# Constant products between the units of the gated attention heads and ahead of their gate products

**Profiler page.** How to read it: one execution, slowest core, us unless ns; L and a number is a source line. 1 busy time by engine, 2 the same in 40 slices (tenths; PEclk the granted TensorE clock), 3 DMA queues, 4 the chain that set the end, 5 groups by cost and what they waited for, 6 DMA issues and landing times. The chain is left out here.

```text
span 2308.5 us, 27149 instructions
## 1 busy us (share of the span) xinstructions
PE 1747.0 (76%) x8708; PEld 1370.4 (59%) x8708; DVE 1110.7 (48%) x2611; ACT 658.9 (29%) x1144; POOL 580.0 (25%) x514
## 2 busy tenths in 40 slices
PE   5878877779934799999088888876198886449993
PEld 3646655569931577777067667675165665337772
DVE  1344344454443687887354646553544444361113
ACT  0212211246624433231053543521021112003330
POOL 0016343324410000000020203200066667113330
PEclk9888877869975799999588988975587888559997
DMA  3023000021122100000100000000223232301112
GB/s 70 1 59 104 0 8 8 8 72 55 54 68 72 44 1 1 1 1 0 54 1 1 0 0 0 0 3 2 64 74 93 80 123 86 25 9 35 37 37 82
DMA packets 82507, 82.80 MB, mean 36 GB/s; under 512 B 38273, under 2 KB 62551, under 8 KB 82168
## 3 DMA queue, kind: packets, MB, share of 16 engines
q1 hardware_dynamic: 73724, 65.38, 10.3%
q0 software_dynamic: 6912, 15.34, 2.3%
q10 hardware_dynamic: 1787, 1.02, 0.2%
HBM read 69.97 MB, written 11.75 MB: 35 GB/s over the span
## 5 line engine op out<-in xcount | busy, mean ns | idle before, releaser
L145 POOL TENSOR_TENSOR norm_rstd<-norm_var_eps,minus_half 114x4 f32<-114x4 f32 x34 | 36.5, 1075 | 677.4 <-DVE norm_var_eps L133 677.1
L536 POOL TENSOR_TENSOR kblock<-qkT,c_mask 128x228 f32<-128x228 f32 (+1 forms) x128 | 108.3, 880 | 308.8 <-DVE qkT L2419 214.1
L619 DVE TENSOR_REDUCE negmax<-psum 114x6 f32<-114x684 f32 x96 | 83.5, 869 | 152.2 <-PE psum L560 151.7
L578 PEld LDWEIGHTS psum<-vals,probsT 114*114 114x114 f32 x1152 | 133.3, 192 | 16.6 <-issue 6.9
L578 PE MATMUL psum<-vals,probsT 114*114 114x17 f32 (+1 forms) x1152 | 135.1, 263 | 7.9 <-ACT probsT L610 7.9
L601 ACT ACTIVATE probs<-probs 114x684 f32<-114x684 f32 x96 | 74.0, 771 | 210.0 <-DVE probs L623 210.0
L545 PE MATMUL psum<-c_ident 128*114 128x384 f32 x312 | 122.2, 517 | 2.1 <-DVE h L475 2.1
L2074 DVE TENSOR_TENSOR_SCAN state<-decay,drive 128x456 f32<-128x456 f32 x96 | 105.6, 1100 | 11.2 <-ACT decay L1977 11.1
L560 PE MATMUL psum<-kblock,qkT 128*114 128x228 f32 (+2 forms) x384 | 103.1, 416 | 9.9 <-ACT vals L2350 5.0
L570 PEld LDWEIGHTS psum<-c_ident,probs 114*114 114x114 f32 x576 | 69.0, 151 | 47.6 <-ACT probs L601 32.7
L570 PE MATMUL psum<-c_ident,probs 114*114 114x114 f32 x576 | 82.3, 285 | 17.9 <-ACT probs L601 14.6
(11 more groups left out here) (490 smaller groups left out, 4458.0 us busy)
## 6 DMA issues: line engine op xcount, KB each, us to landing
mix_staged<-i_w_dram SPq DMA_DIRECT2D x32, 288.0 KB, 2.9
plane_raw<-b_w_dram SPq DMA_DIRECT2D x16, 384.0 KB
mix_staged<-i_w_dram SPq DMA_DIRECT2D x16, 384.0 KB, 5.3
back<-rows_out SPq DMA_DIRECT2D x16, 342.0 KB
plane_raw<-b_w_dram SPq DMA_DIRECT2D x8, 576.0 KB
mixed<-i_w_dram SPq DMA_DIRECT2D x16, 288.0 KB
mixed<-i_w_dram SPq DMA_DIRECT2D x8, 384.0 KB
mix_staged<-i_w_dram SPq DMA_DIRECT2D x16, 192.0 KB, 3.1
```

The lines of the kernel that those rows point to most:

```text
L536: ins = pool.tensor_tensor(att.kblock[:, b, c, :, :], kT[:, c, cols(b)].unsqueeze(1).to_broadcast(shape), att.mask[:, :].unsqueeze(2).to_b ...
L578: mm = pe.matmul(att.context(u)[:, n, :], att.probsT[:, u % 2, n, :], att.vals[:, u // 2, u % 2 * UNIT_HEADS + n, :], start=True, stop=True)
L619: v.tensor_reduce(att.negmax[:, u % 2, :].rearrange("t (a n) -> t a n", a=2), att.pair(2 * (u % 2)), AX.X, ALU.max, negate=True)
```

**Old kernel.**

| what | value |
|---|---|
| median of three executions | 2307.16 us (2295.2 to 2319.18) |
| profiled execution, its time and span | 2310.39 us, 2308.5 us |
| TensorE busy | 1747.0 us, 76% |
| VectorE busy | 1110.7 us, 48% |
| mean granted clock of TensorE | 0.822 |
| second turn of the gated heads, units about | 1304 to 1332 us |
| granted clock 1298 to 1304, 1306 to 1310, 1312 to 1328 | 1.00, 0.50, 1.00 |
| granted clock 1330 to 1344, 1346 to 1356 | 0.50, 1.00 |
| idle of TensorE before the context that starts at 1326.40 | 0.98 us |
| VectorE busy in 1318:1320, 1320:1322, 1322:1324 | 1.79, 1.75, 1.69 us |

**Reference program.**

```
qkv = (x @ qkv_w + qkv_b).reshape(B, N, 3, H, HD)
qkv = jnp.transpose(qkv, (2, 0, 3, 1, 4))
q, k, v = (qkv[0], qkv[1], qkv[2])
q = _layernorm(q, q_norm_w, q_norm_b)
k = _layernorm(k, k_norm_w, k_norm_b)
attn = jax.nn.softmax(jnp.einsum('bhqd,bhkd->bhqk', q * scale, k), axis=-1)
o = jnp.einsum('bhqk,bhkd->bhqd', attn, v)
o = jnp.transpose(o, (0, 2, 1, 3))
o = (masked_gates[..., None] * o).reshape(B, N, H * HD)
return o @ proj_w + proj_b
```

**Change tried.** One constant product, behind the transposes of the next unit, goes into each unit of the gated heads, into the context bank of the unit before; it waits until that context has been rescaled. Three more go between the transposes of x and the gate products of each turn.

```diff
@@ heads_tensor
         if u + 1 < UNITS:
             transposes(u + 1)
+        if att.context_first:
+            pe.wait_ge(att.context_done, turn(i, u, UNITS))
+            stream_constants(pe, core, core.bank[7 - u % 2][0:T, 0:384], 1)
         if not att.context_first:
             context(u)
             pe.wait_ge(att.context_done, turn(i, u, UNITS))
@@ gated_heads_stage, TensorE
                     pe.wait_ge(s["xn_ready"], turn(i))
                     transpose_for_experts(pe, core, bank[0:2], xn, s["xT_psum"])
                     pe.wait_ge(s["h_done"], turn(i, 0))
+                    stream_constants(pe, core, bank[7][0:T, 0:384], 3)
                     pe.wait_ge(s["xT_split"], turn(i))
                     for b in range(GROUP):
                         mm = product_by_rows(pe, bank[6][0:T, cols(b, GATES)], xT, cols(b), w,
```

**After the run.** Change in run time: -0.49%.

The changed kernel takes 2297.28 us (median of ten executions, 2287.53 to 2301.72) against 2309.31 us for the kernel before (ten executions, 2295.2 to 2321.92). The ratio is 0.9951, 95% interval 0.9927 to 0.9974: faster by half a per cent, 12 us. The profiled execution took 2298.18 us.

The account below looks back on a forecast made before the run. TensorE was taken to bound the gated heads. Price less returns gave -3.1 us a turn, -12 us over four turns, discounted to -9 us: 2298 us, 8 times in 10 between 2282 and 2316.

Parts of the forecast that it names:

- Price: Each product in the gated heads' units takes 0.66 us; pure delay in five of eight units, 3.3 us a turn.
- The wait for the rescaling one unit back: In the gated heads' units, the new wait should be met before TensorE reaches it.
- Last context and output transposes: End of the units: with gaps mostly filled, context from 2.55 to about 1.3 us, transposes from 4.82 to 2.4.
- the fall that the prediction feared would come anyway: Clock fall at 1328.6 comes despite filled gaps: +2 us a turn, about 2318 us; no separate chance given.
- Output products: Behind the output transposes: the 1.90 us gap stays and costs the clock again; 1.5 of 10.98 us counted as saved.
- First query products: Before the query products, three products (2 us) fit into TensorE's wait from 1352 to 1354 and save 1.3 us.
- The sum: Whole turn: 3.3 - 1.2 - 2.4 - 1.5 - 1.3 = -3.1 us; four turns -12 us, discounted to -9 us.

**Why the time came out near the prediction, and where its steps missed.**

The main cause of the 12 us: constant products in the idle gaps at the end of the units keep TensorE's clock at 1.00 over the end of the turn. Before, the clock fell to 0.50 behind gaps of 0.98, 0.98 and 1.16 us; with a product in each, the gaps are 0.34, 0.33 and 0.47 us, the output transposes take 2.56 us in place of 4.82, and the output products 8.03 in place of 10.98. Products in these three units alone, twelve in the whole program, brought 2291.24 us (ratio 0.9923, 0.9889 to 0.9956); leaving out of them the one ahead of the output transposes put the kernel back to 2304.58 us (0.9991, 0.9955 to 1.0026) and every turn to 99.0 us. Over all traces, the output transposes took 2.56 us in 16 of 16 turns where all three gaps were filled, and 4.22 to 4.82 us in 15 of 16 where at least the gap ahead of them was open. The Trainium skill says on the page "TensorE: Matmul & The Clock Gate", in "Part 1: The HAM clock gate", that the throttled state is the default and that activity releases it; the trace agrees, with 0.50 behind the gaps before and 1.00 from 1308 to 1346 us with the gaps filled.

- Price: the prediction had 0.66 us for a product and 3.3 us a turn for the five units in which TensorE has no gap. Measured: 0.65 us each, and with the products of those five units alone three turns grew by 3.2, 3.4 and 0.5 us and the kernel took 2321.61 us (ratio 1.0062, 1.0025 to 1.0099). Without them, with the other products kept, it took 2280.85 us (0.9891, 0.9812 to 0.9969; four executions), 16 us under the changed kernel by the medians, with turns of 90.8 to 92.5 us in place of 95.6. This step was right; by these runs 20 of the changed kernel's 44 products are a cost without a return.
- The wait for the rescaling one unit back: expected to be met ahead of time. No idle time stands before any of the units' products in the second turn. Right.
- Last context and output transposes: forecast -1.2 and -2.4 us a turn, measured -1.17 and -2.26. Right in mechanism and size; the fall that the prediction feared would come anyway did not come in any of the four turns. The prediction took the three gaps as one. With the gap of 1.16 us left open and the two of 0.98 us filled, the transposes took 4.22 us in all four turns, so this gap was enough there. It is not enough every time: with all three gaps open and only the three products ahead of the gates added, the transposes of one turn in four still took 2.56 us.
- Output products: this term was mis-sized. The prediction counted 1.5 us back, on the ground that the 1.90 us gap ahead of them stays empty and costs the clock again for a while. In the changed kernel the gap stays and the clock does not fall; the term is 2.95 us. The assumed cost is real in other runs (9.71 us in place of 8.03 in two turns of four with products in the last three units only), so the gap costs the clock in some turns and not in others, which the rows of one kernel did not tell.
- First query products: forecast -1.3 us from filling the wait for the split of x. The stretch became 1.54 us shorter, but the prediction left out what follows: the clock then fell at the first scores, where it had been 1.00, and that stretch became 1.59 us longer. In this trace the step is given back from the second turn on; the first turn kept its gain (23.08 us for gate and query products, 25.70 before). With the units' products alone, without the three, a turn took 95.68, 95.63 and 93.97 us, no longer than with them. Why the clock fell at the first scores stays open: it did so as well in turns without the three products, when only the last three units had theirs.
- The sum: -3.1 us a turn forecast, -3.37 measured, because the output products' extra 1.45 us and the unforeseen 1.59 us at the first scores cancel. Twelve us were forecast for four turns, discounted to nine; twelve were measured. That the forecast of 2298 us met 2297.28 us is partly luck: two terms were wrong in opposite directions, the stage itself became 15.6 us shorter of which 12.2 arrived at the end, and the kernel before came out 2 us higher over ten executions than over the three known at the time.

What stays open is the share of the three products ahead of the gates. In the traces the stage, from its first transposes of x to those of the next stage, takes 392.60 us with them and 394.84 us without them beside all eight units' products, but 375.11 and 391.67 us beside the products of the last three units, where the gate and query products alone differ by 3.1 us a turn (22.22 us with them, 25.33 without). By medians the kernel without them takes 2305.57 us against 2297.28 with them, and with products in the last three units only 2291.24 against 2280.85; but in both pairs the intervals against the kernel before overlap, the second rests on four executions on one side, and alone the three make no difference that shows (2308.31 us, ratio 0.9990, 0.9953 to 1.0026).

**What to carry to other kernels.**

Filler work on TensorE paid here only in time when the engine would have been idle: look in the timeline for the gaps right before a stretch of half clock and put it there, in an amount that fits the gap (0.65 us into gaps of 0.98 to 1.16 us). In units where TensorE already had no gap the same product was its full length lost, 0.65 us each, by that price 13 us over the kernel; 11 us were measured with those products alone. And follow the clock through the whole turn before adding up gains: 1.54 us saved at the query products came back as 1.59 us lost at the first scores.

**What the runs showed of the hardware that was not expected.**

- A short gap can be enough to lose the clock. One gap of 1.16 us left open brought the output transposes from 2.56 to 4.22 us in all four turns (granted clock 1.00 just ahead of the gap, 0.50 behind it), though TensorE had worked with gaps of at most 0.34 us ahead of it in that turn's last units.
- The same gap costs the clock in one turn and not in another. A gap of 2.46 us ahead of a variance product was followed by 1.70 to 1.79 us for that group in three turns of the changed kernel, and by 1.03 us in its first turn and in all four before; with all three gaps open ahead of them, the output transposes took 2.56 us in one turn and 4.47 to 4.82 us in the other three of the kernel with only the three products ahead of the gates; the gap of 1.90 us ahead of the output products was followed by 8.03 us in some turns and 9.71 us in others of one run. The Trainium skill, "TensorE: Matmul & The Clock Gate", in "Part 1: The HAM clock gate", tells that the watch on activity runs free of the kernel, so that one kernel shows different numbers of slow matmuls depending on where in the watch's cycle it starts; the traces fit that, though none shows the watch itself.
- Turns of one kernel can repeat closely (99.03, 99.00 and 98.99 us before; 99.02, 99.01 and 99.00 us with two of the gaps filled), so what one open gap costs is paid in each of them. They need not: with only the three products ahead of the gates, turns of 93.27, 97.22 and 98.88 us stand in one execution.
